# Dividing the degree sums of a two-layer graph network between VectorE and TensorE

**Profile.** How to read it: one execution, slowest core, us unless ns; L and a number is a source line. 1 busy time by engine, 2 the same in 40 slices (tenths; PEclk the granted TensorE clock), 3 DMA queues, 4 the chain that set the end, 5 groups by cost and what they waited for, 6 DMA issues and landing times.

```text
span 487.0 us, 5026 instructions
## 1 busy us (share of the span) xinstructions
PE 441.1 (91%) x1768; PEld 287.6 (59%) x1768; DVE 359.4 (74%) x533; ACT 249.1 (51%) x325; POOL 47.7 (10%) x62
## 2 busy tenths in 40 slices
PE   4588979999988978998999988999999999999992
PEld 0022424444465556677766565787878788888861
DVE  0020719297998899689645679998999999998982
ACT  1000000003456077376334677978696969696941
POOL 1010000000200200001011112010202020102020
PEclk9859989999999998999999998999999999999997
DMA  8999999899995999999488776899999999996000
GB/s 340 412 422 418 418 422 420 329 421 375 425 375 203 424 417 380 422 421 420 163 280 291 260 245 237 329 354 380 359 391 359 374 357 385 364 375 250 0 23 22
DMA packets 24505, 161.43 MB, mean 332 GB/s; under 512 B 2848, under 2 KB 3104, under 8 KB 5408
## 3 DMA queue, kind: packets, MB, share of 16 engines
q1 hardware_dynamic: 23328, 159.02, 83.3%
q10 hardware_dynamic: 1152, 2.10, 1.1%
HBM read 159.01 MB, written 2.10 MB: 331 GB/s over the span
## 4 chain that ended last, share of the span: by engine, by line
PE 49%; DVE 19%; DMA 13%; ACT 8%; issue 4%; SPq 4%; POOL 3%; POOLq 0%; DVEq 0%; ACTq 0%
PE bank L765 19%; DVE low_blocks L548 12%; PE bank L781 9%; PE bank L782 8%; PE bank L783 8%; DMA staging_blocks<-adj_in 5%; ACT hi_a L403 4%; DMA blocks<-adj_in 4%; DMA blocks<-rows_in 2%; SPq L336 2%; PE bank L798 2%; PE bank L835 2%; ACT feat L431 2%; DVE work L614 1%; DMA early_blocks<-rows_in 1%
## 5 line engine op out<-in xcount | busy, mean ns | idle before, releaser
L548 DVE TENSOR_TENSOR low_blocks<-blocks,hi_a 128x1024 fp32r<-128x1024 f32 x168 | 199.4, 1216 | 19.6 <-ACT hi_a L403 19.4
L403 ACT ACTIVATE hi_a<-blocks 128x1024 fp32r<-128x1024 f32 x168 | 167.9, 1050 | 28.4 <-PE bank L783 22.4
L781 PE MATMUL bank<-hi_a,hi_x 128*128 128x512 f32 x256 | 103.6, 405 | 6.0 <-DVE low_blocks L548 5.5
L782 PE MATMUL bank<-low_blocks,hi_x 128*128 128x512 f32 x256 | 100.4, 392 | 0.0
L783 PE MATMUL bank<-hi_a,lo_x 128*128 128x512 f32 x256 | 100.4, 392 | 0.0
L765 PE MATMUL bank<-blocks,scaled 128*128 128x512 f32 x208 | 91.9, 594 | 0.0
L765 PEld LDWEIGHTS bank<-blocks,scaled 128*128 128x128 f32 x208 | 39.1, 190 | 45.0 <-issue 43.7
L781 PEld LDWEIGHTS bank<-hi_a,hi_x 128*128 128x128 f32 x256 | 48.4, 189 | 24.1 <-DVE low_blocks L548 13.6
L781 PE MATMUL bank<-hi_a,hi_y 128*128 128x512 f32 x112 | 46.5, 415 | 9.7 <-DVE low_blocks L548 5.8
L783 PEld LDWEIGHTS bank<-hi_a,lo_x 128*128 128x128 f32 x256 | 48.3, 189 | 10.5
L782 PEld LDWEIGHTS bank<-low_blocks,hi_x 128*128 128x128 f32 x256 | 48.6, 190 | 9.0
(11 more groups left out here) (83 smaller groups left out, 388.3 us busy)
## 6 DMA issues: line engine op xcount, KB each, us to landing
blocks<-adj_in SPq DMA_DIRECT2D x120, 1024.0 KB, 6.3
early_blocks<-adj_in SPq DMA_DIRECT2D x12, 1024.0 KB, 14.0
staging_blocks<-adj_in SPq DMA_DIRECT2D x5, 1024.0 KB, 10.9
blocks<-rows_in SPq DMA_DIRECT2D x5, 1024.0 KB, 8.3
late_y_blocks<-adj_in SPq DMA_DIRECT2D x4, 1024.0 KB, 5.8
feat<-x_in SPq DMA_DIRECT2D x8, 256.0 KB, 13.2
out<-work ACTq DMA_DIRECT2D x8, 256.0 KB, 3.9
late_y_blocks<-rows_in SPq DMA_DIRECT2D x1, 1024.0 KB, 17.5
```

Source lines behind the costliest of these rows:

```text
L403: nc.scalar.activation(hi_a[:, half % NHI, :], slot_of(u.load.slot)[:, h * HALF:(h + 1) * HALF], ACT.Copy).then_inc(hi_ready, 1)
L548: nc.vector.tensor_tensor(low_of(u.load.slot)[:, here], slot_of(u.load.slot)[:, here], hi_a[:, half % NHI, :].bitcast(f32), ALU.subtract). ...
L781: nc.tensor.matmul(dst[:, :], hf, ha, start=start and kk == 0, stop=False)
L782: nc.tensor.matmul(dst[:, :], hf, la, start=False, stop=False)
```

**Old kernel.**

| What | Value |
|---|---|
| median of three runs | 489.87 us |
| profiled execution, its span | 488.8 us, 487.0 us |
| TensorE busy | 441.1 us (91%) |
| VectorE busy | 359.4 us (74%) |
| ScalarE busy | 249.1 us (51%) |
| 140 to 160 us: TensorE, VectorE busy; DMA share | 15.66 us, 18.71 us; 0.73 |
| 160 to 180 us: the same | 18.92 us, 18.32 us; 1.01 |
| 180 to 200 us: the same | 16.30 us, 19.93 us; 0.99 |
| 300 to 400 us: the same | 98.90 us, 93.56 us; 0.96 |

**Task.**

```python
A_hat = adj + eye(4096)
d = rsqrt(A_hat.sum(axis=1))                    # where the sum is above 0, otherwise 0
x = layernorm(x + (d[:, None] * A_hat * d[None, :]) @ x @ W.T + b)
scale = 1 / (adj.sum(axis=1) + beta)
x = layernorm(x + scale[:, None] * (adj @ x + beta[:, None] * x) @ kernel + bias)
```

**Patch.** VectorE adds six blocks of panel 2 instead of four, six of panel 5 and seven of panel 6 instead of eight. TensorE sums two blocks of panel 2 fewer. In panel 5 it sums blocks 6 and 7 and `part`, in panel 6 block 7 and `part`, and ScalarE copies these sums out of PSUM at the place of the row sums in the program. In panel 5 the row sums now stand behind the product of block (3, 5) instead of before it; in panel 6 their place among the products is the old one. Panels 5 and 6 are no longer folded on VectorE.

```diff
-ADDED = {0: 0, 1: 0, 2: 4, 3: 6, 4: 8, 5: 8, 6: 8}
+ADDED = {0: 0, 1: 0, 2: 6, 3: 6, 4: 8, 5: 6, 6: 7}
...
-    "u02 u11 u10 s42 s52 s62 p2 s72 r2",
+    "u02 u11 u10 s62 p2 s72 r2",
...
-        items = [Use(0, J, t) for J in first] + [Use(0, t - 1, I) for I in range(t - 1, -1, -1)] + [Use(0, J, t) for J in rest]
-        if t < FROM_ROWS:
-            items.insert(len(items) - ROWSUM_BEHIND, Sum("r", 0, t))
+        items = [Use(0, J, t) for J in first] + [Use(0, t - 1, I) for I in range(t - 1, -1, -1)]
+        rest = [Use(0, J, t) for J in rest]
+        if t in SUMMED:
+            items += [Sum("s", J, t) for J in range(ADDED[t], LAST)] + [Sum("p", 0, t), rest[0], Sum("s", 7, t), rest[1], Sum("r", 0, t)] + rest[2:]
+        else:
+            items += rest
+            if t < FROM_ROWS:
+                items.insert(len(items) - ROWSUM_BEHIND, Sum("r", 0, t))
...
-            return bank[LAST - t % 2] if t in SUMMED else bank[LAST]
+            return bank[LAST - t % 2] if t < WHOLE else bank[LAST]
...
-            def copy_sums(n):
-                act.wait_ge(summed, summed_count(SUMMED[n], LAST))
-                nc.scalar.activation(fold_f[:, :], sums_in(SUMMED[n])[:, :], ACT.Copy).then_inc(sums_copied, 1)
+            def copy_sums(t):
+                act.wait_ge(summed, summed_count(t, LAST))
+                if t >= 1:
+                    act.wait_ge(rowsum_saved, t)
+                if t > WHOLE:
+                    act.wait_ge(y_ready, t - WHOLE)
+                nc.scalar.activation(fold_f[:, :], sums_in(t)[:, :], ACT.Copy).then_inc(sums_copied, 1)
...
-            for n in range(len(SUMMED)):
-                if n >= 1:
-                    act.wait_ge(rowsum_saved, n)
-                copy_sums(n)
             chunks = [l for row in load_stages for l in row if l.chunk is not None]
-            for u in [u for st in stages for u in st]:
+            for u in [u for items in program for u in items]:
+                if isinstance(u, Sum):
+                    if u.kind == "r" and u.I in SUMMED:
+                        copy_sums(u.I)
+                    continue
...
-                    pe.wait_ge(rowsum_saved, l.I - 1)
+                    pe.wait_ge(rowsum_saved, l.I - 1 if l.I < WHOLE else l.I)
...
-                    pe.wait_ge(folded, t + 1 - len(SUMMED))
+                    pe.wait_ge(folded, sum(r not in SUMMED for r in range(t + 1)))
```

**Estimate beforehand.** The prediction took data waits to bound panel 2 and VectorE to set the pace in panels 5 and 6. Panel 2 counted nothing, panel 6's terms cancelled, and panel 5's delay stayed: 489.9 + 3.2 = 493.1 us, range 489.5 to 495.6.

**Outcome.** Run time went up by 1.5%.

The changed kernel takes 497.19 us (median of four runs, 496.44 to 497.58) against 489.9 us: ratio 1.0147, interval 1.013 to 1.0165. It is 7.3 us slower. The profiled execution took 497.58 us, its span is 495.8 us (before 487.0).

What follows compares the result with a forecast made beforehand.

Steps and rivals of the forecast that it cites:

- Panel 2 counts for nothing: Panel 2, where the kernel waits for data: VectorE's two extra additions, 2.29 us each, fit its wait; nothing counted.
- two sums fewer shorten TensorE's wait for the block that lands at 65.53 us: Panel 2 on TensorE: two sums fewer before that block shorten the idle stretch of 2.08 us.
- The row sums of panel 5 start 3.2 us later, near 160.0: Panel 5 on TensorE: added sums and one more product ahead move the row sums from 156.78 to about 160.0.
- TensorE's next product, forecast at 161 as before: TensorE behind panel 5's row sums: removed waits are paid back by added sums, so the product starts at 161.
- The saving follows the row sums by 1.1 us as before, so all of panel 6 moves by 3.2 us: VectorE's start into panel 6: its copy comes 1.1 us after the row sums begin; everything behind moves about 3.2 us later.
- The addition dropped in panel 6 gives 2 us back, which its two sums take again: Panel 6 behind the low part awaited at 187.22: about 2 us back, taken again by two sums of 0.9 us.
- The loss stays to the end: After panel 6: TensorE is nearly without idle time, so the 3.2 us loss stays, giving 493.1 us.
- VectorE might catch up the delay: Strongest opposing way, panels 5 and 6: TensorE's waits go, about 488.5 us; faster by over 0.2% was given 0.15.
- The 488.5 us put down for this way: Catch-up total: waits of 1.47, 0.96, 2.23 us, one panel 2 sum and half-pace stretch gone, less 4.5 us of sums.

Runs made afterwards that it cites:

- four further kernels that move the saving: Kernel before with only panel 5's row sums moved 491.31 us; panel 5 alone 493.73; change with those row sums early 494.17; change with ScalarE's copies later 496.31.
- the first four experiments: Panel 2's part alone 490.64 us; kernel before with only panel 5's row sums moved 491.31; panel 5's part alone 493.73; change with those row sums early 494.17.

**Why the prediction had the side right and the size wrong.**

The prediction was 493.1 us, 3.2 us slower, all of it by way of panel 5. Measured were 7.3 us. Run alone, panel 5's part cost 4.2 us (ratio 1.0085) and panel 6's part 3.1 us (1.006); panel 2's part gave 1.0014, with 1 inside its interval. The product of the three ratios, 1.016, agrees with 1.0147 for the whole.

**The main cause** is that VectorE, which paces TensorE in panel 6, starts that panel later. Its first act there is to save the row sums of panel 5, and that moved from 157.87 to 163.54 us. All additions and low parts of panel 6 stand behind it in VectorE's order (the low part of a block is what TensorE's split product waits for), and TensorE's product behind the fifth low part moved from 187.22 to 192.54 us. From the saving to that product it is 29.4 us before, 29.0 us after, and 29.0 us in three of four further kernels that move the saving; in the fourth, with the copies later, it is 30.2 us, with a wait of VectorE of 1.27 us in it. Panel 5's part, in which all this lies, made 4.2 of the 7.3 us. The kernel before, with the row sums of panel 5 moved behind one more product and nothing else, lost 1.8 us. The changed kernel with these row sums (and the copy that feeds them) one product earlier, all sums kept, was 4.7 us slower than the kernel before instead of 7.3.

**Panel 2 counts for nothing: held, as far as can be told.** Run alone, panel 2's part gave the ratio 1.0014 (0.9994 to 1.0034), so up to 1.7 us are not excluded. That two sums fewer shorten TensorE's wait for the block that lands at 65.53 us was wrong: the wait grew from 2.08 to 3.14 us, and the block landed at 65.53 again.

**The row sums of panel 5 start 3.2 us later, near 160.0: held.** They started at 161.20 us. Measured from panel 4's row sums, to leave out 0.87 us that this execution had lost already, they came 3.55 us later. Moving them behind one product alone made 2.2 us of that. The remaining 1.4 us are three added sums of 0.9 to 1.0 us less the wait of 1.47 us that they replaced; the other wait that went, 0.96 us, is already taken off in the 2.2. TensorE's next product, forecast at 161 as before, came at 162.64: from panel 4's row sums 1.0 us later than before.

**The saving follows the row sums by 1.1 us as before, so all of panel 6 moves by 3.2 us: this step failed.** It followed by 2.34 us. The prediction looked at TensorE's and VectorE's order and not at ScalarE's. There the copy of the sums waits 12.90 us for the last sum, with a chunk sum and the high part of one more block behind it; VectorE makes the low part of that block from it before it saves. With the copies moved behind those high parts, the saving followed by 0.99 us. So the late start was mis-sized: measured from panel 4's row sums the saving came 4.8 us later, 2.2 by TensorE's order, 1.4 by the sums, 1.25 by ScalarE's order. That the last term costs time is not shown: the kernel with the copies moved took 496.3 us, inside the noise of the change, and other delays of up to 1.6 us each fell into its profile.

**The addition dropped in panel 6 gives 2 us back, which its two sums take again: this step failed.** Panel 6's part, put at nothing, cost 3.1 us alone. The two sums and the gaps beside them took 2.3 us, not 1.8. What the addition gives back hung on TensorE's pace: from the product behind the fifth low part to the end of the sixth it took 7.3 us before, with a stretch at half pace in it, and 5.7 us with panel 6's part alone at full pace, so 1.7 us came back there; in the changed kernel the half pace fell in the same place, it took 7.3 us again, and nothing came back. And ScalarE's copy, which the prediction did not look at, put a second loss behind the row sums: from these to the product behind panel 7's features the kernel before took 24.7 us, panel 6's part alone 25.9, and the change with the copies moved later 24.7 again. How often the half pace falls there, and with it how the 3.1 us divide, stays open.

**The loss stays to the end: held.** It was 8.7 us at 235 us and 8.7 us at 297 us in the two profiles.

**VectorE might catch up the delay: it did not.** From 170 to 196 us it worked without a gap in the changed kernel. The 10.5 us that it was relieved of became idle time ahead of the save (12.48 us) and behind the sixth low part (11.34 us), where its fixed order held nothing that it could start. The 488.5 us put down for this way do not follow from its own terms: 489.9 less 4.66 us of waits and 0.9 for one sum, plus 4.5 us of sums, is 488.8, and the half-pace stretch, worth 1.7 us, would make it about 487 (an estimate from these numbers).

One rival was not run by itself. The queue that issues the loads also waits for the last sum of panel 5, 12.5 us where it waited 8.8 us for an addition, and the DMA share between 140 and 160 us fell from 0.73 to 0.53. Against it as the main cause stands that VectorE had no wait between its second addition of panel 6 and the sixth low part in the changed kernel, so that no transfer held it there. With the copies moved later, where the queue waited 14.4 us, VectorE did idle 1.27 us ahead of that second addition; the profile does not name the cause, and waits of 1.3 and 1.4 us stand at the same place of panel 5 in two of the traces.

**What to carry to other kernels.**

Taking work off the engine that sets the pace did not help here, because it came off the end of a panel, while the value that starts the next panel was made to pass through two more steps, sums on TensorE and a copy on ScalarE, and came later. Before such a change, find what releases the engine that sets the pace and what it releases, and ask whether the work comes out of the stretch between them. When a result moves to another engine, write down the fixed order of every engine that it passes, and ask what stands behind its wait: a copy of 0.6 us that waits 12.9 us holds back all that follows it.

**What the runs showed of the hardware.**

TensorE falls to half pace for a stretch of some 3 to 4 us behind some short waits of 1.9 to 2.2 us and not behind others, and where this happens differs from profile to profile: at 188 us before, at 194 us after, at 147 us with panel 6's part alone, at 145 and again at 176 us with ScalarE's copies moved; with panel 6's part alone none followed the wait of 2.19 us at 188 us. Successive matmuls are then 0.43 us apart instead of 0.23. The Trainium skill, page "TensorE: Matmul & The Clock Gate", Part 1, says that the gate knows two levels, 1.2 and 2.4 GHz. The granted clock in these traces agrees: after the change it is 0.50 of full from 194.0 to 197.2 us and 1.00 from 188 to 192 us. A single such stretch is worth 1.4 to 1.9 us, an estimate from its length and the two spacings, which is as much as some of the differences sought here. Times of the kernel before spread by 3.5 us on the chip of the first four experiments (487.91 to 491.42 us), so that differences under a microsecond could not be told.
